# Expert stage: where ScalarE gives the last replacing value, and how VectorE finishes the last expert

## The diff under test

ScalarE's loop over the experts is replaced by a first expert, a loop over six, and a last one. An expert's fourth value (the last pair's) is no longer given at the end of `weigh`; it is given in the next expert's `hide`, after the two halves of that expert's first hidden block. For the last expert every value is given right after its pair is scaled, and VectorE finishes each pair (add, add, flag, replace) before it takes the next one. The arithmetic is the same. The helper `experts` had no other user.

```diff
--- before.py
+++ after.py
@@ -1912,12 +1912,6 @@
         FIRST, LOADS = 2, 2 + 2 + 1 + M + 1
         QT = R // 2
 
-        def experts(eng, *steps):
-            with eng.Fori(0, k.NEXP // 2) as i:
-                for j in range(2):
-                    for step in steps:
-                        step(i * 2 + j, j, i)
-
         def pair(a, j, q):
             return a[:, j, 2 * q:2 * q + 2, :].rearrange("p r d -> p (r d)")
 
@@ -1978,29 +1972,40 @@
                 for x in (hid_ready, scaled, valued):
                     x.credit(act)
 
-                def hide(e, j, turn):
+                def hide(e, j, owed):
 
                     for m in range(M):
                         for h, (a, b) in enumerate(halves):
                             wait(act, hidden, e * 2 * M + 2 * m + h)
                             nc.scalar.activation(hid[:, m, a:b], pH[h][:, 0:b - a], ACT.Relu, bias=b1[:, j, m:m + 1]).then_inc(hid_ready.sem, 1)
+                        if m == 0 and owed:
+                            give_value(e * QT - 1, QT - 1)
 
                 def give_value(n, q):
                     wait(act, signed, n)
                     act.wait_ge(finite.sem, finite.of(n - 2))
                     nc.scalar.activation(value[:, q % 2, :], sign[:, q % 2, :], ACT.Copy, scale=-1e4).then_inc(valued.sem, 1)
 
-                def weigh(e, j, turn):
+                def weigh(e, j, at_once):
 
                     for q in range(QT):
                         wait(act, row_tile, e * R + 2 * q + 1)
                         for r in (2 * q, 2 * q + 1):
                             m = nc.scalar.activation(yo[:, j, r, :], yo[:, j, r, :], ACT.Copy, scale=xb[:, j, r, D:D + 1])
                         m.then_inc(scaled.sem, 1)
-                        if q:
+                        if at_once:
+                            give_value(e * QT + q, q)
+                        elif q:
                             give_value(e * QT + q - 1, q - 1)
-                    give_value(e * QT + QT - 1, QT - 1)
-                experts(act, hide, weigh)
+                hide(0, 0, False)
+                weigh(0, 0, False)
+                with act.Fori(0, k.NEXP // 2 - 1) as i:
+                    for j in (1, 0):
+                        e = i * 2 + (2 - j)
+                        hide(e, j, True)
+                        weigh(e, j, False)
+                hide(k.NEXP - 1, 1, True)
+                weigh(k.NEXP - 1, 1, True)
 
             @block.vector
             def _(dve):
@@ -2035,6 +2040,15 @@
                         dve.wait_ge(got[j], turn_ * (16 * R) + 16 * R)
                     wait(dve, finite, n)
                     nc.vector.tensor_tensor(v, v, pair(xr, j, q), ALU.add).then_inc(summed.sem, 1)
+
+                def finish_at_once(e, j, turn_):
+                    dve.wait_ge(stored.sem, stored.of(e - 2))
+                    for q in range(QT):
+                        for r in (2 * q, 2 * q + 1):
+                            wait(dve, out, e * R + r)
+                            nc.vector.tensor_tensor(yo[:, j, r, :], pY[r % 2][:, 0:D], b2[:, j, :], ALU.add).then_inc(row_tile.sem, 1)
+                        flag(e * QT + q, j, q)
+                        replace(e * QT + q, j, q, turn_)
 
                 def finish(e, j, turn_):
                     dve.wait_ge(stored.sem, stored.of(e - 2))
@@ -2056,7 +2070,7 @@
                         finish(i * 2 + j, j, i)
                 turn(k.NEXP - 1, 1, 0)
                 finish(k.NEXP - 2, 0, k.NEXP // 2 - 1)
-                finish(k.NEXP - 1, 1, k.NEXP // 2 - 1)
+                finish_at_once(k.NEXP - 1, 1, k.NEXP // 2 - 1)
 
             @block.tensor
             def _(pe):
```

## What the kernel has to compute

```python
# T = 6250 tokens, D = 256, F = 1024, E = 8 experts, C = 977 places per expert
buf = jnp.zeros((E, C, D)).at[idx, pos_safe].set(x, mode='drop')
hmid = jax.nn.relu(jnp.einsum('ecd,edf->ecf', buf, w1) + b1[:, None, :])
ybuf = jnp.einsum('ecf,efd->ecd', hmid, w2) + b2[:, None, :]
y_tok = ybuf[idx, pos_g] * (prb * kept)[:, None]
y = jnp.nan_to_num(y, nan=0.0, posinf=10000.0, neginf=-10000.0)
return x + y
```

## The kernel as it stood

| what | before |
|---|---|
| median of three runs | 3152.34 us (3149.85 to 3155.16) |
| the profiled execution, its own time | 3154.78 us |
| its span in the profile | 3153.0 us |
| TensorE busy over the span | 2775.3 us (88%) |
| VectorE, ScalarE, GpSimd busy | 72%, 59%, 61% |
| expert stage: first transpose to the end of the span | 2650.45 to 3153.0 us |
| chain of waits of the last part: line 2091 (`down`), line 2082 (`up`) | 7% and 6% of the span |
| first matmuls of `up` in the last passage between experts (8 instructions) | 3075.44 us, for 3.44 us |
| ScalarE's last value of the expert before, in that passage | 3080.28 us, for 0.63 us |
| time of a row tile in `down` (from add to add on VectorE) | 3.45 us |
| granted clock, 2841 to 2865 us / 2900 to 2926 us (`up` of two experts) | 1.00 / 0.93 |

### One profiled run, no edit

How to read it: one execution, slowest core, us unless ns; L and a number is a source line. 1 busy time by engine, 2 the same in 40 slices (tenths; PEclk the granted TensorE clock), 3 DMA queues, 4 the chain that set the end, 5 groups by cost and what they waited for, 6 DMA issues and landing times. The chain is left out here.

```text
span 3153.0 us, 70836 instructions
## 1 busy us (share of the span) xinstructions
PE 2775.3 (88%) x16494; PEld 2112.5 (67%) x16601; DVE 2255.6 (72%) x7307; ACT 1872.6 (59%) x4558; POOL 1929.6 (61%) x1955
## 2 busy tenths in 40 slices
PE   0997899999999999789999999999997765999997
PEld 0885555566655566478888888888886763665664
DVE  3898777777777777499999999999995752232222
ACT  6785555555555555478888888887884351223222
POOL 5564777777777777577777777777772334322222
PEclk9998999999999999999999999999998556999998
DMA  7643333333333333366666666666666152213210
GB/s 193 240 162 107 130 124 126 126 129 127 129 124 124 125 127 129 115 201 209 214 206 214 205 213 208 210 211 206 211 211 104 47 185 78 64 61 107 68 61 9
DMA packets 238192, 460.32 MB, mean 146 GB/s; under 512 B 52982, under 2 KB 152842, under 8 KB 237880
## 3 DMA queue, kind: packets, MB, share of 16 engines
q0 software_dynamic: 88144, 239.64, 23.0%
q1 hardware_dynamic: 148390, 219.08, 21.9%
q10 hardware_dynamic: 1600, 0.92, 0.1%
HBM read 290.77 MB, written 175.44 MB: 148 GB/s over the span
## 5 line engine op out<-in xcount | busy, mean ns | idle before, releaser
L1054 POOL DMA_INDIRECT s_y<-ysctab,s_w x830 | 799.4, 963 | 265.6 <-issue 257.1
L1186 PE MATMUL s_pO<-s_eq,s_msg 128*128 128x128 f32 x6640 | 913.2, 281 | 36.7 <-DVE s_msg L1153 24.5
L1186 PEld LDWEIGHTS s_pO<-s_eq,s_msg 128*128 128x128 f32 x6640 | 843.7, 192 | 140.0 <-issue 122.4
L786 POOL DMA_INDIRECT rec<-e_rec,e_place x784 | 758.6, 968 | 265.3 <-issue 206.0
L1102 ACT COPY sums<-s_pO x831 | 482.6, 581 | 209.7 <-PE s_pO L1186 209.5
L1181 PE MATMUL s_pO<-s_zero_b 128*128 128x512 bf16 x725 | 276.9, 382 | 30.7 <-issue 22.9
L951 PE MATMUL e_pW<-e_fc,e_h 64*128 64x256 f32 x1568 | 299.7, 461 | 2.6 <-DVE e_rec L880 2.5
L1082 ACT ACTIVATE s_eq<-iota,s_w 128x128 f32<-128x128 f32 x830 | 287.5, 397 | 10.5 <-DMA s_w<-rec 10.5
L879 DVE TENSOR_SCALAR e_rec<-e_pW,e_shb 128x128 f32<-128x128 f32 x392 | 136.2, 348 | 216.7 <-PE e_pW L951 215.3
L1143 DVE TENSOR_TENSOR s_ev<-s_y,s_w 128x384 f32<-128x384 f32 x415 | 227.1, 547 | 41.6 <-DMA s_y<-ysctab,s_w 38.0
L2082 PE MATMUL x_pH<-x_xT,x_w 128*128 128x489 f32 (+1 forms) x512 | 223.2, 596 | 19.3 <-ACT x_hid L1986 18.4
(11 more groups left out here) (300 smaller groups left out, 4931.0 us busy)
## 6 DMA issues: line engine op xcount, KB each, us to landing
s_w<-rec SPq DMA_DIRECT2D x208, 528.0 KB
s_y<-ysctab,s_w POOLq DMA_INDIRECT x830
ysctab<-n_ysc SPq DMA_DIRECT2D x49, 256.0 KB, 2.1
rec<-e_rec,e_place POOLq DMA_INDIRECT x784
buf<-e_zeros SPq DMA_DIRECT2D x48, 172.0 KB
x_w<-in_L_ffn_w SPq DMA_DIRECT2D x16, 512.0 KB, 5.4
x_w<-in_L_ffn_w SPq DMA_DIRECT2D x8, 1024.0 KB, 7.4
x_xb<-buf SPq DMA_DIRECT2D x8, 952.0 KB
```

The source lines that it names most:

```text
L786: pool.indirect_dma_start(k.rec, bass.IndirectOffsetOnAxis(ap=place[:, j, g:g + 1], axis=0), rec[:, j, g, :], None).then_inc(sent[j].sem, 16)
L1054: pool.indirect_dma_start(y[:, s_, :], None, k.ytab, bass.IndirectOffsetOnAxis(ap=w[:, c_, q, D + 1:D + 2].bitcast(I32), axis=0)).then_inc ...
L1186: add = nc.tensor.matmul(pO[:, bass.ds(at[q] + a * P, P)], msg[:, m % 4, g % 2, 2 * a:2 * a + 2, :].rearrange("p b u -> p (b u)"), eq[:, m ...
```

## A guess before measuring

The prediction took TensorE to set the expert stage's time; 18.4 + 8.5 + 3.5 = 30.4 us, less a little, gave 3123 us as likeliest, range 3117 to 3132, or near 3130 with the clock drops still there.

## On the chip

The kernel after takes 3122.87 us (median of five runs, 3119.03 to 3124.8), beside 3153.71 us for the kernel before in the same comparison (3149.85 to 3156.7). The ratio is 0.99, with a 95% interval of 0.9887 to 0.9913: about 31 us, or 1%, faster. The profiled execution took 3122.87 us, its span is 3121.1 us.

What follows compares the result with a forecast made beforehand.

Steps and rivals of the forecast that it cites:

- The wait: Expert stage, passages between experts: TensorE's seven waits for ScalarE's relu, 2.6 us each, nearly vanish, taking 18.4 us off the path.
- The half clock behind the wait: First-layer matmuls after five of seven waits: if idle time brings the clock drop, ending it gives 5 x 1.70 = 8.5 us.
- The end: Last expert's final adds, sum and stores: finishing at once, with two stores left, ends the kernel 3.5 us earlier.
- VectorE holds up a row tile by 1.6 us: Earlier in the last expert: some row tiles held up by about 1.6 us, inside the 3.45 us TensorE takes per row.
- The way to a slower kernel: Seven passages: next rows and weights load late, TensorE waits for DMA over 4 us each; about 3155 us, slower chance 0.02.
- the first term: Expert passages: the 18.4 us forecast for removing TensorE's seven waits for ScalarE's relu.

## Review

### Why the prediction was right

The main cause: ScalarE, which keeps its program order, stood in the old expert's last replacing value, waiting for VectorE's sign, while two finished outputs of the new expert's first layer waited for its relu, and TensorE waited for their banks. With that value moved behind the two relus and nothing else changed, the kernel took 3128.07 us instead of 3153.85 us, 25.8 of the 31 us that the whole change gave. The idle time of TensorE cost twice: the wait itself, and in five of the seven passages a half clock behind it.

- **The wait, forecast at 18.4 us.** Right, and slightly too small. The trace before shows seven waits of 2.6 us, 18.4 in all; after, the waits of TensorE have no such line. On the chain of waits an undisturbed round of one expert went from 59.22 us (from the start of one `down` to the next, 2807.70 to 2866.92) to 56.44 us (2742.09 to 2798.53), that is 2.78 us for a wait shown as 2.63. Seven times makes 19.5 us. The forecast's count was short because the eight matmuls before the wait are shown busy for 3.44 us but start 0.41 us apart: the ninth could start 3.28 us after the first, so a wait that is counted from the end of the busy time misses some 0.15 us. The reason given holds too: ScalarE's second relu ends 0.65 us before the sign is there, so the value is not late for VectorE. That TensorE would "hardly wait" is also right, but without any margin: in all seven passages after, the weights of the ninth instruction are loaded only when the first relu has ended (3055.01 and 3055.06 in the last one), which costs about 0.1 us each time. The undisturbed round before, from `down` to `down`:

```profile
2807.70 27.64 PE x_pY L2091 x128
...
2866.92 27.64 PE x_pY L2091 x128
```

- **The half clock behind the wait, forecast at 5 x 1.70 = 8.5 us, if the idle time brings it.** Right, and the condition is shown. In five of the seven passages of the kernel before the granted clock of 4 us around the end of the wait was 0.62 to 0.70, and the 56 matmuls took 24.90 us; in the other two it was 1.00 and they took 23.20 us. In the kernel before, weight loads that begin 0.82 us apart right behind the wait (2.64 us of idle TensorE) are 0.41 us apart some 3 us later, the two levels of 1.2 and 2.4 GHz:

```profile
3082.91 0.34 PEld L2082 LDWEIGHTS x_pH<-x_xT,x_w 128*128 128x128 f32 x1 [0.48 <-issue]
3083.73 0.33 PEld L2082 LDWEIGHTS x_pH<-x_xT,x_w 128*128 128x128 f32 x1 [0.48 <-issue]
...
3086.19 0.19 PEld L2082 LDWEIGHTS x_pH<-x_xT,x_w 128*128 128x128 f32 x1 [0.22 <-issue]
3086.60 0.19 PEld L2082 LDWEIGHTS x_pH<-x_xT,x_w 128*128 128x128 f32 x1 [0.22 <-issue]
```

  With three unread matmuls put into each wait of the kernel before, and the wait for the relu left as it was, the clock stayed at 1.00 in all seven passages and the kernel took 3145.27 us instead of 3153.85 us, 8.6 us less. The Trainium skill, TensorE: Matmul & The Clock Gate, section "HAM oscillation — how this bites in real kernels", describes the same course: a wait between bursts of matmuls, and a next burst that starts at the lower clock. This case's traces agree on the course, but the waits of that page are longer ones than the 2.63 us measured here, and the measurement decides: five of these seven shorter waits were enough.
- **The end, forecast at 3.5 us.** Right, 3.7 to 3.8 us. From the last matmul to the end of the span it was 17.91 us before, 14.17 us after, and 14.12 us with the last expert's order changed alone. The time of that kernel (3152.04 beside 3153.85 us, ratio 0.9983 to 1.0002) can't tell 3.8 us from none, since one kernel's executions lie further apart than that (3149.85 to 3156.7 us); the trace can.
- **VectorE holds up a row tile by 1.6 us, which costs nothing.** Right. The third row tile's add comes 8.52 us after the first one's (3091.38 - 3082.86) instead of 6.83 us, the fourth's at 10.28 us as before (10.29), and the last `down` takes 27.91 us in both kernels. TensorE works on the other bank meanwhile.
- **The way to a slower kernel, loads that come too late for the shorter rounds.** It did not happen: TensorE waits for DMA once, 26.9 us before the first expert, as before. In the round that begins at 2769.72 the loads end by about 2790, and the transposes that need them come behind `up`, at 2796.06.

The sum by the chain: 7 x 2.78 + 5 x 1.70 + 3.74 = 31.7 us. The first expert's `up`, which follows the long wait for DMA and begins at half clock in both kernels, took 28.50 us instead of 28.21; that leaves 31.4 us. The expert stage, from its first transpose to the end of the span, went from 502.55 us (2650.45 to 3153.0) to 471.17 us (2649.93 to 3121.1), which is 31.4 us. The forecast of 3123 us came from a sum of 30.4 us "less a little" off 3152.34 us; the measured difference is 30.8 us of the medians. That 3123 us meets the median of 3122.87 us so closely is partly luck: the executions lie between 3119.03 and 3124.8 us, the first term was 1.1 us too small, and the median of the kernel before moved by 1.4 us with two more executions.

What stays open: why two of the seven equal waits left the clock alone. In the kernel with the last expert's order alone it was two of seven again, but other ones (the second and the fifth, where the kernel before had the third and the sixth), so it doesn't belong to an expert. In both kernels the two lie three passages apart. No run here was made to find out.

### What to carry to other kernels

Where two stages of a software pipeline meet, look at the engine that serves both in program order: the late answer of the old stage can hold back the first work of the new one. Put the owed work behind as many of the new stage's instructions as its input's delay covers (two relus here, done 0.65 us before the sign came), and check in the trace that nothing else waits for it. Look also at what still stands ahead of the new work: here it is the third pair's value, and TensorE's ninth weight load comes right behind the relu that follows it, with no time to spare. When TensorE waits for microseconds, count also the slower matmuls behind the wait: here 8.5 us on top of 19.5. At the end of a kernel, where there is nothing left to overlap, finishing each piece at once is worth the time that the skewed order adds, 3.7 us here.

### What was not expected of the hardware

A wait of only 2.63 us between matmuls was enough to bring TensorE to half clock (a granted clock of 0.62 to 0.76 over 4 us around its end) in ten of fourteen passages: five of seven in the kernel before, and five of seven in the one with the last expert's order alone; in the other four it stayed at 1.00. Filling it with matmuls that nobody reads made the kernel 8.6 us faster, at no other cost that the trace shows.
